# A routed expert stage: slots routed by fours instead of pairs, deeper rings, and W2 loaded from DRAM

**Profiler page.** The page is one execution under the profiler, slowest core; times in us unless marked ns, Lnnn a source line. Parts: engine busy times, 40 slices in busy tenths (PEclk is TensorE's granted clock), DMA queues, the critical chain, the costliest instruction groups (busy, mean ns, idle before and its releaser), DMA issues. The chain is left out here.

```text
span 1649.8 us, 27389 instructions
## 1 busy us (share of the span) xinstructions
PE 1212.6 (74%) x9493; PEld 876.9 (53%) x9493; DVE 904.1 (55%) x2730; ACT 671.8 (41%) x1303; POOL 212.6 (13%) x318
## 2 busy tenths in 40 slices
PE   5878688566778888786875567788968757588681
PEld 2545454244545655454542345456767757477581
DVE  5665466754475544554677544755345656656412
ACT  3322254352244443222543522444326646366361
POOL 1000000000000001000000000000012323323332
PEclk7678697775589978775886765799559979899796
DMA  9990000000000000000000000000014435355352
GB/s 353 379 392 11 1 2 1 1 1 1 1 0 1 2 7 8 1 1 1 1 1 0 1 1 1 1 2 1 8 30 134 133 97 144 90 142 131 116 166 77
DMA packets 67400, 100.59 MB, mean 61 GB/s; under 512 B 8699, under 2 KB 30715, under 8 KB 66878
## 3 DMA queue, kind: packets, MB, share of 16 engines
q1 hardware_dynamic: 62782, 89.54, 17.4%
q0 software_dynamic: 4480, 9.30, 1.6%
HBM read 54.38 MB, written 44.41 MB: 60 GB/s over the span
## 5 line engine op out<-in xcount | busy, mean ns | idle before, releaser
L594 DVE TENSOR_REDUCE arena<-ps 128x8 f32<-128x512 f32 x128 | 87.7, 685 | 121.6 <-PE ps L492 120.5
L384 POOL TENSOR_SCALAR var<-moments 128x4 f32<-128x4 f32 x44 | 11.2, 255 | 1085.9 <-DVE moments L372 1085.9
L665 ACT ACTIVATE arena<-arena 128x512 f32<-128x512 f32 x128 | 80.5, 630 | 158.7 <-DVE arena L597 158.3
L1807 PE MATMUL ps<-e_x_t,e_w 128*128 128x128 f32 x992 | 142.7, 289 | 3.1 <-DVE e_x_t L1974 3.1
L1818 PE MATMUL ps<-e_w,e_h_t 128*128 128x144 f32 x992 | 143.6, 289 | 0.0
L1807 PEld LDWEIGHTS ps<-e_x_t,e_w 128*128 128x128 f32 x992 | 127.8, 200 | 6.2 <-DVE e_x_t L1974 5.8
L1818 PEld LDWEIGHTS ps<-e_w,e_h_t 128*128 128x128 f32 x992 | 130.0, 192 | 0.0
L1974 DVE COPY e_x_t<-ps 128x128 f32<-128x128 f32 x124 | 36.0, 290 | 159.1 <-PE ps L1799 158.8
L524 PE MATMUL ps<-v_pairs,arena 128*64 128x18 f32 x2048 | 92.4, 227 | 28.2 <-DVE arena L608 22.9
L508 PE MATMUL ps<-causal,ident_bf 128*128 128x512 bf16 x256 | 92.8, 450 | 24.5 <-ACT arena L671 19.7
L1920 POOL DMA_INDIRECT rows<-e_y,e_place x93 | 89.2, 959 | 155.0 <-DVE e_place L2021 140.2
(11 more groups left out here) (422 smaller groups left out, 2388.3 us busy)
## 6 DMA issues: line engine op xcount, KB each, us to landing
rows<-zero SPq DMA_DIRECT2D x128, 260.0 KB, 7.9
e_w<-in_w SPq DMA_DIRECT2D x124, 256.0 KB, 2.8
e_x<-rows SPq DMA_DIRECT2D x124, 65.0 KB, 2.6
w_exp<-in_w SPq DMA_DIRECT2D x1, 4096.0 KB, 19.7
rows<-e_y,e_place POOLq DMA_INDIRECT x93, 3.0
w_exp<-in_cols SPq DMA_DIRECT2D x1, 1328.0 KB, 13.1
w_exp<-in_cols SPq DMA_DIRECT2D x1, 1152.0 KB, 8.1
xt_all<-in_xt SPq DMA_DIRECT2D x4, 256.0 KB, 11.0
```

What stands on the lines that cost most here:

```text
L594: own.after(nc.vector.tensor_reduce(mx[:, n % 2], sc, AX.X, ALU.max))
L665: nc.scalar.activation(prob[:, n % 2], prob[:, n % 2], ACT.Exp, scale=scale).then_inc(S["expd"], 1)
L1807: mm = nc.tensor.matmul(ps[:, H + s % 2, 128 * j:128 * j + 128], self.w1[:, s % R, 128 * j:128 * j + 128], self.x_t[:, s % 2], start=True, ...
```

**Starting point.**

| what | before |
|---|---|
| median time of 3 runs | 1642.46 us |
| the profiled execution: its own time | 1651.54 us |
| the profiled execution: span of the records | 1649.8 us |
| PE, DVE, ACT, POOL busy, share of the span | 74%, 55%, 41%, 13% |
| L1799, the transposes of x: first and last start | 1233.8 and 1613.1 us |
| L1799: idle time of PE before them, waiting for the x load | 90.7 us in 45 waits, longest 13.1 us |
| L1920, scatters: idle time of POOL before them, waiting for place | 140.2 us in 45 waits |
| L1855, copies of W2 on ACT | 124, mean 615 ns |
| L1853, copies of the router columns on ACT | 93, mean 244 ns |
| L1781, x loads: median from issue to landing | 2.6 us |
| DMA share and GB/s, 1370 to 1420 us | 0.52, 139 |

**Computes.**

```python
B, S, D, FF, E, L = (8, 256, 128, 512, 16, 4)

def _unipool_layer(xt, router, W1, W2):
    logits = xt @ router
    probs = jax.nn.softmax(logits, axis=-1)
    w = jnp.max(probs, axis=-1)
    idx = jnp.argmax(probs, axis=-1)

    def body(acc, params):
        w1, w2, i = params
        h = jax.nn.silu(xt @ w1) @ w2
        sel = jnp.where(idx == i, w, 0.0)
        return (acc + sel[:, None] * h, None)
    out, _ = jax.lax.scan(body, jnp.zeros_like(xt), (W1, W2, jnp.arange(W1.shape[0])))
    return out
...
xt, _ = jax.lax.scan(step, xt, routers)
...
x = _layernorm(x + _L3_ffn_ref(x, L3_ffn_routers, L3_ffn_W1, L3_ffn_W2), axis=-1)
```

**Change tried.** Choose, ranks, place and the copy of the token numbers now take four slots at a time instead of two. Rings grow: x and W1 from 6 to 8, W2 from 3 to 6, x^T and h^T from 2 to 3; results y get 16 places of their own, apart from the ring of x. The transpose runs two slots ahead of the first product instead of one, the second product two slots behind instead of one. W2 comes from DRAM by a DMA that ScalarE issues, four slots ahead; the router columns are copied by GpSimd. SyncE, ScalarE and GpSimd read the table for four slots at once. The table is worked out with slots on partitions (128x16 operations instead of 128x496) and spread by one matmul. In the diff removed lines are mostly left out.

```diff
-PAIRS = (SLOTS + 1) // 2
+GROUPS = (SLOTS + 3) // 4
...
-    RING = 6
+    RING = 8
+    HOLD = 4
+    W2_RING = 6
...
+    def held(self, s):
+        return 4 * (s // 4 % self.HOLD) + s % 4
...
     def sync(self, sp):
...
+            for g in range(GROUPS):
+                e, at = self.experts_of(SP, 4 * g), self.rows_of(SP, 4 * g)
+                for s in self.slots(g):
+                    k, n = s % R, self.number(r, s)
+                    if s >= R:
+                        sp.wait_ge(S["hid"], self.at("hid", n - R + 1))
+                    sp.dma_start(self.w1[:, k], self.io["w1"][:, bass.ds(e[s % 4], 1), :]
+                                 .rearrange("p o f -> p (o f)")).then_inc(S[f"loaded{k}"], 16)
+                if g == 0:
+                    for k in range(self.HOLD):
+                        if r:
+                            sp.wait_ge(S[f"routed{k}"], self.routed_to(r - 1, GROUPS - self.HOLD + k))
+                        else:
+                            sp.wait_ge(S[f"routed{k}"], self.at(f"routed{k}", 0))
+                for s in self.slots(g):
+                    k, n = s % R, self.number(r, s)
+                    if s >= R:
+                        sp.wait_ge(S["turned"], self.at("turned", n - R + 1))
+                        sp.wait_ge(S["y_out"], self.at("y_out", n - R + 1))
+                        if r + 1 < ROUNDS:
+                            sp.wait_ge(S["numbered"], self.at("numbered", self.group(r, (s - R) // 4) + 1))
+                        else:
+                            sp.wait_ge(S["placed"], self.at("placed", self.group(r, 0) + s - R + 1))
+                    sp.dma_start(self.x[:, k], P.rows[r % 2][bass.ds(at[s % 4], SLOT), :])\
+                        .then_inc(S[f"loaded{k}"], 16)
...
     def tensor(self, pe):
...
+        def table(r):
+            pe.wait_ge(S["spread"], self.at("spread", r + 1))
+            nc.tensor.matmul(ps[:, RANK, 0:3 * SLOTS], P.all_bf[:], self.spread[:].rearrange("p k s -> p (k s)"),
+                             start=True, stop=True).then_inc(S["shown"], 1)
...
         for r in range(ROUNDS):
+            routed = r + 1 < ROUNDS
+            table(r)
             turn_x(r, 0)
+            turn_x(r, 1)
             for s in range(SLOTS):
                 product1(r, s)
+                if s + 2 < SLOTS:
+                    turn_x(r, s + 2)
+                if s >= 2:
+                    product2(r, s - 2)
+                if routed and s >= 7 and s % 4 == 3:
+                    ranks(r, (s - 7) // 4)
+            if routed:
+                ranks(r, GROUPS - 2)
+            product2(r, SLOTS - 2)
             product2(r, SLOTS - 1)
+            if routed:
+                ranks(r, GROUPS - 1)
...
     def scalar(self, act):
...
-        def copy_w2(r, s):
+        e = []
+        def load_w2(r, s):
             n = self.number(r, s)
-            e = act.value_load(self.table[0:1, 0, s:s + 1], min_val=0, max_val=NE - 1)
-            if s >= 3:
-                act.wait_ge(S["summed"], self.at("summed", n - 2))
-            if r + 1 < ROUNDS:
-                nc.scalar.copy(self.w2[:, n % 3, :, 0:NE],
-                               P.w2_route[:, bass.ds(e, 1), :, NE * r:NE * r + NE].rearrange("p o j n -> p (o j) n"))
-            nc.scalar.copy(self.w2[:, n % 3, :, NE:NE + D],
-                           P.w2_exp[:, bass.ds(e, 1), :].rearrange("p o (j d) -> p (o j) d", j=HC))\
-                .then_inc(S["w2_out"], 1)
+            k = n % self.W2_RING
+            if s % 4 == 0:
+                e[:] = self.experts_of(mybir.EngineType.Activation, s)
+            if n >= self.W2_RING:
+                act.wait_ge(S["summed"], self.at("summed", n - self.W2_RING + 1))
+            act.dma_start(self.w2[:, k, :, NE:NE + D], self.io["w2"][:, bass.ds(e[s % 4], 1), :]
+                          .rearrange("p o (j d) -> p (o j) d", j=HC)).then_inc(S[f"w2_in{k}"], 16)
...
             act.wait_ge(S["tabled"], self.at("tabled", r + 1))
+            for s in range(4):
+                load_w2(r, s)
             for s in range(SLOTS):
                 silu(r, s)
+                if s + 4 < SLOTS:
+                    load_w2(r, s + 4)
+                if routed and s >= 7 and s % 4 == 3:
+                    half_tanh(r, (s - 7) // 4)
+                if s >= 2:
+                    scale_y(r, s - 2)
+            if routed:
+                half_tanh(r, GROUPS - 2)
+            scale_y(r, SLOTS - 2)
             scale_y(r, SLOTS - 1)
             if routed:
+                half_tanh(r, GROUPS - 1)
...
     def gpsimd(self, pool):
...
+        def copy_head(r, s):
+            n = self.number(r, s)
+            if s % 4 == 0:
+                e[:] = self.experts_of(mybir.EngineType.Pool, s)
+            if n >= self.W2_RING:
+                pool.wait_ge(S["summed"], self.at("summed", n - self.W2_RING + 1))
+            nc.gpsimd.tensor_copy(self.w2[:, n % self.W2_RING, :, 0:NE],
+                                  P.w2_route[:, bass.ds(e[s % 4], 1), :, NE * r:NE * r + NE]
+                                  .rearrange("p o j n -> p (o j) n")).then_inc(S["headed"], 1)
+        def numbers(r, g):
+            slots = self.slots(g)
+            k, m, h = slots.start % R, len(slots), self.held(slots.start)
+            pool.wait_ge(S["y_out"], self.at("y_out", self.number(r, slots.stop)))
+            nc.gpsimd.tensor_copy(self.y[:, h:h + m, NE + D + 1:NE + D + 2], self.x[:, k:k + m, D + 1:D + 2])\
+                .then_inc(S["numbered"], 1)
+        def route(r, s):
+            g = s // 4
+            n = self.group(r, g)
+            if s % 4 == 0:
+                pool.wait_ge(S["numbered"], self.at("numbered", n + 1))
+                pool.wait_ge(S["weighed"], self.at("weighed", n + 1))
+                pool.wait_ge(S["placed"], self.at("placed", n + 1))
+            h = self.held(s)
+            pool.indirect_dma_start(P.rows[(r + 1) % 2], bass.IndirectOffsetOnAxis(self.place[:, h:h + 1], 0),
+                                    self.y[:, h, NE:NE + ROW], None).then_inc(S[f"routed{g % self.HOLD}"], 16)
+        for r in range(ROUNDS - 1):
+            pool.wait_ge(S["tabled"], self.at("tabled", r + 1))
+            copy_head(r, 0)
+            for s in range(SLOTS):
+                if s + 1 < SLOTS:
+                    copy_head(r, s + 1)
+                if s % 4 == 2 and s >= 6:
+                    numbers(r, (s - 6) // 4)
+                if s >= 9:
+                    route(r, s - 9)
+            for s in range(SLOTS - 9, SLOTS):
+                if s == 4 * (GROUPS - 1):
+                    numbers(r, GROUPS - 1)
+                route(r, s)
...
     def vector(self, dve):
...
         def slot_table(r):
...
+            of, lane = self.of, P.lane[:]
             own.wait()
             own.after(V.tensor_tensor(c, P.base[:], P.expert_row[:], ALU.subtract))
             own.mark(V.tensor_copy(P.base[:], P.expert_row[:]))
             own.after(V.tensor_scalar(n, c, 1.0 / SLOT, 127.0 / SLOT - 0.5 + 1.0 / 256, ALU.mult, ALU.add))
             own.after(V.tensor_scalar(n, n, ROUND, -ROUND, ALU.add, ALU.add))
             own.after(V.tensor_tensor_scan(last, P.col("ones")[:, 0:NE], n, 0.0, ALU.mult, ALU.add))
+            own.mark(V.tensor_scalar(ends, last, lane, None, ALU.is_le))
             own.after(V.tensor_tensor(first, last, n, ALU.subtract))
+            own.mark(V.scalar_tensor_tensor(out=of[:, 0], in0=P.expert_row[:], scalar=1.0 / SLOT, in1=first,
+                                            op0=ALU.mult, op1=ALU.subtract))
+            own.mark(V.scalar_tensor_tensor(out=of[:, 1], in0=first, scalar=float(SLOT), in1=c, op0=ALU.mult,
                                             op1=ALU.add))
+            own.after(V.scalar_tensor_tensor(out=o, in0=first, scalar=lane, in1=ends, op0=ALU.is_le,
+                                             op1=ALU.subtract))
+            own.mark(V.tensor_reduce(self.found[:, 0:1], ends, AX.X, ALU.add))
+            own.after(V.tensor_tensor(self.both[:], of[:], o[:, None, :].to_broadcast([128, 2, NE]), ALU.mult))
+            own.after(V.tensor_reduce(self.found[:, 1:3], self.both[:], AX.X, ALU.add))
+            own.mark(V.tensor_scalar(self.found[:, 3:4], self.found[:, 0:1], float(NE - 1), None, ALU.min))
+            own.mark(V.tensor_scalar(self.found[:, 4:5], self.found[:, 1:2], lane, None, ALU.add))
+            own.after(V.scalar_tensor_tensor(out=self.found[:, 5:6], in0=lane, scalar=-float(SLOT),
+                                             in1=self.found[:, 2:3], op0=ALU.mult, op1=ALU.add))
+            own.after(V.tensor_scalar(self.found[:, 5:6], self.found[:, 5:6], 0.0, float(SLOT), ALU.max, ALU.min))
+            V.tensor_tensor(self.spread[:], P.col("ident")[:, None, 0:SLOTS].to_broadcast([128, 3, SLOTS]),
+                            self.found[:, 3:6].rearrange("p (k o) -> p k o", o=1).to_broadcast([128, 3, SLOTS]),
+                            ALU.mult).then_inc(S["spread"], 1)
```

(124 more changed lines are left out.)

132 lines of the change are left out of this document (49 added, 83 removed).

**Forecast.** The prediction took reuse of an x buffer, not TensorE, to bound the experts stage. Routed rounds 3 to 7 us more each, round ends 0 to 2 more, last round 3 less: sum +12 us, 1654 us, between 1612 and 1680.

**Outcome.** New time over old: 1.0388, so slower.

The kernel takes 1709.45 us (median of 4 runs, 1704.45 to 1715.45) against 1644.15 us before on the same chip: ratio 1.0388, 95% interval 1.0331 to 1.0446. It is slower by 3.9%, and outside the predicted range. Ratios leave out runs more than 1.5% above the fastest of their kernel: that is one here, 1668.88 us, of the ten with x released slot by slot, and it is in their median all the same.

The account below looks back on a forecast made before the run.

Parts of the forecast that it names:

- the routed rounds: Experts stage: with start and drain a routed round takes 91 to 95 us, 3 to 7 more than before.
- the starts of rounds: At a round's end: table about 2.5 us sooner, but seven scatters and x queued behind 2 MB of weights; 0 to 2 us more.
- the last round: The round without the x buffer loop was to give 3 us back.
- TensorE doesn't set the pace: Experts stage, 379 us: TensorE waits 90.7 us for x loads; without lateness a slot takes it 2.0 us.
- the loop of x: Reuse of an x buffer through place, scatter, numbers and load stays: 12.4 to 13.1 us per four slots.
- two TensorE steps with ranks 4.4: First term of the x loop, from the transpose of slot 4g+4: two TensorE steps with ranks take 4.4 us.
- four slots took about 12.4 us before: Routed rounds of the kernel before: the x loop was put at about 12.4 us per four slots.
- GpSimd's order: GpSimd copies group g's numbers behind group g-1's first scatter, hence its place; x of slot 4g+8 waits for them.
- The scatters that were also named: At a round's end seven scatters follow each other at 1.27 us; part of the 0 to 2 us more.
- W2 by DMA isn't on the path: W2 loads in the experts stage have six buffers of lead, so they don't lie on the path.
- The other side as forecast: Numbers don't bind, routed rounds run near 2.0 to 2.3 us a slot: 15 us a round back, about 1595 us.

**Why the prediction was wrong.**

The kernel went from 1644.15 to 1709.45 us (ratio 1.0388, 1.0331 to 1.0446); forecast was 1654, between 1612 and 1680, with slower by over 1% the likeliest at 0.38. The forecast had the right loop and the right direction, but three terms of its sum were too small: the routed rounds (3 to 7 us more each were said, 10.4 to 12.0 measured), the starts of rounds (0 to 2 more, 3.4 to 4.9 measured), and the last round (3 less, 3.8 more measured).

**Main cause.** x of a slot needs a buffer that is free. With 8 buffers, a release by groups of four, and transposes two slots ahead of the product, the load for slot 4g+8 can be issued only after the results of slot 4g+3 are scaled, one TensorE step (the work of one slot, 2 us) before the transposes want it. Every four slots TensorE waits 2.7 to 4.0 us for x (18 times in the three routed rounds) and then runs at the lower clock, so that the same matmuls took 17.6 us more and the waiting 15.3 us more over these rounds. With 12 buffers for x and W1 and nothing else changed the kernel takes 1606.85 us (ratio 0.9756), and four slots take 8.2 us instead of 13.8. With 8 buffers and a release slot by slot it takes 1649.52 (ratio 1.0005), and with the transposes one slot ahead of the product 1675.29 (ratio 1.0143). Three different ways to give the load more time each bring back more than half of the loss, also in the stage taken alone (100.6, 48.3 and 33.6 us of 56.3); this is shown.

**Forecast: TensorE doesn't set the pace, and the work taken from ScalarE and VectorE isn't on the path.** Right: 93 and 71 us of busy time went, and TensorE's waits for x grew from 90.7 to 122.7 us.

**Forecast: the loop of x stays, with place, scatter, numbers and load in it, 12.4 to 13.1 us per four slots.** Right in kind, 13.8 measured. Place of four took 2.41 us (2.4 said), the scatter came 0.82 us later (0.8), the x landed 2.4 us after issue (2.3 to 3.0). The step that missed is "two TensorE steps with ranks 4.4": they took 6.0 us (1302.34 to 1308.36), because the matmuls behind a stall of 3.6 us ran at a granted clock of 0.57. Where the forecast read its two steps in the kernel before, the waits were under 2 us and the clock was 1.00, so those rows showed the steps at a price that the new waits don't leave. The same trace had the other price too: after 11.25 us of waiting at 1337.45 the clock was 0.50 over the next 4 us. A routed round took 97.4 to 99.3 us from its first transpose to its last product, not 91 to 95. The page "TensorE: Matmul & The Clock Gate" of the Trainium skill (section on the clock gate) says that the throttled state is the default and activity releases it; the trace agrees, 0.57 in the 4 us behind the stall and 1.00 in the 6 us after them.

**Forecast: four slots took about 12.4 us before.** A misreading: that is one slow pair of slots, 6.23 us from place to place (1303.54 to 1309.77), doubled. Over a routed round of the kernel before four slots took 11.2 us on average. The forecast of a whole round doesn't rest on it, but it hid how far 12.4 to 13.1 already was from the old pace. The terms as forecast also add up to about 15 us in their middle and not to the 12 that were said.

**Forecast: what holds the numbers is GpSimd's order, behind the scatter and place of the group before.** That chain did end last, but only by 0.6 us: the copy of the numbers ended 0.8 us after the group's last result was scaled. With the numbers copied ahead of that scatter x was issued 0.50 us after that result instead of 1.07, and the kernel took 1698.73 us (ratio 1.0284, an interval that overlaps that of the kernel after; the stage was 7 us shorter). Under the chain that was named lies the wait for the group's last result.

**Forecast: at a round's end 0 to 2 us more.** Wrong, and a good part of the miss: 4.7, 3.4 and 4.2 us more at the three ends and 4.9 at the stage's start. The table did come sooner, by 3.2 us (about 2.5 said). But SyncE reads the table for four slots before its first load, 3.5 us instead of 1.4 (two reads of 0.35 and 0.87 us, and 0.25 us for each of eight values), issues four W1 loads first, and x lands 5.4 to 6.4 us after its issue instead of 2.4 to 2.6. The reading of the table was no term of the forecast; the queueing behind 2 MB was named in it, and its price put too low. With W1 and x asked for slot by slot at the starts and in the last round the kernel took 1692.15 us (ratio 1.0264) and the gap fell by 2 to 3 us; with W2 from SBUF x came 3.3 to 4.2 us after its issue. The scatters that were also named did not bind, but only just: their rows had landed 0.2 to 0.9 us before SyncE was through with the W1 loads (before the change 3.7 to 4.0 us), and with the W1 loads out of the way x waited for them. The page "DMA: Bandwidth & Descriptors" of the Trainium skill (queues, rings and completion order) says that a queue's descriptors are consumed in order on each DMA engine; the trace agrees, the four W1 loads issued from 1354.69 landed at 1360.05 to 1362.14, and the x issued behind them at 1356.89 landed at 1363.22.

**Forecast: the last round gives 3 us back.** Wrong: 74.3 us against 70.5 from first to last transpose. It has no numbers to wait for, but its x stands behind bursts of four W1 loads, with three gaps of 5 to 7 us between transposes. With W1 and x in turn it took 64.4 us, with W2 from SBUF 68.5.

**Forecast: W2 by DMA isn't on the path, having six buffers of lead.** Half right: no product waited for W2, but its 32.5 MB share the DMA engines with W1 and x. Taking them away, with ScalarE's copies put back, brought the kernel to 1693.14 us (ratio 1.0248; the stage was 18 us shorter), and left the stalls of the routed rounds as they were.

**The other side as forecast: x in time, and routed rounds near TensorE's own rate, about 1595 us.** That is what the ring of 12 does, at 1606.85 us: a routed round takes 69 to 70 us from first transpose to last product, and the starts of rounds stay as slow as after the change.

**What to carry to other kernels.**

Count a ring's slack in steps: its length, less the steps that the consumer runs ahead, less the steps until a buffer is released, less the size of the group in which it is released, but for one; what is left must cover the load's latency. Here, with the results two steps behind the product, that is 8 - 2 - 2 - 3 = 1 step after the change (1709.45 us), 2 with the transposes one slot ahead (1675.29), 4 on paper with a release slot by slot (1649.52; what the four W1 loads ahead of x take of it wasn't isolated) and 5 with 12 buffers (1606.85). A larger group and a longer lead both spend that slack, and taking work off engines that don't set the pace doesn't earn it. When waits become fewer and longer, price the work behind each at the low clock, and put the one load that everything waits for ahead of the bulk loads on its queue.

**What the runs showed of the hardware.**

- Few long waits cost TensorE its clock where many short ones didn't. In the kernel before no wait inside a routed round was over 2.6 us, and behind each of 1.2 us and more the granted clock was 1.00. After the change 17 of the 18 waits of 2.7 to 4.0 us were followed by 4 us at 0.57 to 0.64, and one (2.85 us) by 1.00. Over a routed round that is 0.86 to 0.89 against 0.96 to 0.97.
- The queue that ScalarE issues on moved W2 in 65472 packets of 497 bytes on average, and they took 6.6% of 16 DMA engines' span of 1711.4 us, which is 28 ns a packet.
- An x load took a median of 5.5 us to land instead of 2.5 when nothing stalled any more (DMA share 0.94, 281 GB/s in a window of a routed round), at no cost in time as long as it was asked for four slots earlier.
- The last scattered rows of a round landed 3.7 to 4.0 us after the issue of their scatter with W2's loads beside them, and 2.4 to 2.9 us after it with W2 copied in SBUF.
